# Issuing the blank fill of the expert slots in the sort's program instead of ahead of the node-table stores

**Profile.** The page is one execution under the profiler, slowest core; times in us unless marked ns, Lnnn a source line. Parts: engine busy times, 40 slices in busy tenths (PEclk is TensorE's granted clock), DMA queues, the critical chain, the costliest instruction groups (busy, mean ns, idle before and its releaser), DMA issues. The chain is left out here.

```text
span 3264.0 us, 46694 instructions
## 1 busy us (share of the span) xinstructions
PE 2459.5 (75%) x11793; PEld 1866.2 (57%) x11794; DVE 2032.3 (62%) x3696; ACT 805.1 (25%) x3192; POOL 1927.8 (59%) x1956
## 2 busy tenths in 40 slices
PE   4475666467787777777777777777777778699998
PEld 3332333356666666666666666666555668467665
DVE  4599888856666666666666666666666665234434
ACT  4365444211111111111111111111111133122222
POOL 1276556277777777777777777777777724111111
PEclk8798888788888888888888888888888855799999
DMA  9400000044444444444444444444333443231310
GB/s 271 137 1 1 1 0 1 7 110 109 111 109 111 109 111 109 111 111 110 111 109 111 109 111 109 111 109 108 106 106 106 105 136 121 78 112 66 113 65 8
DMA packets 138291, 305.42 MB, mean 94 GB/s; under 512 B 30205, under 2 KB 65551, under 8 KB 138104
## 3 DMA queue, kind: packets, MB, share of 16 engines
q0 software_dynamic: 82384, 224.79, 25.3%
q1 hardware_dynamic: 48828, 73.56, 7.2%
q10 hardware_dynamic: 7020, 6.40, 0.6%
HBM read 259.69 MB, written 49.89 MB: 95 GB/s over the span
## 5 line engine op out<-in xcount | busy, mean ns | idle before, releaser
L873 POOL DMA_INDIRECT e_rows<-node_table,e_index x1568 | 1485.4, 947 | 472.6 <-issue 435.0
L1073 PE MATMUL ps<-e_msgsb,e_hotsb 128*128 128x260 f32 x3904 | 1032.1, 423 | 2.2
L1073 PEld LDWEIGHTS ps<-e_msgsb,e_hotsb 128*128 128x128 f32 x3904 | 821.7, 217 | 158.6 <-DVE e_msgsb L939 20.3
L939 DVE TENSOR_TENSOR e_msgsb<-e_rows,ps 128x1024 f32<-128x1024 f32 x490 | 574.4, 1213 | 0.3 <-ACT ps L996 0.3
L918 DVE TENSOR_REDUCE e_vals<-ps 128x64 f32<-128x192 f32 x245 | 86.8, 354 | 623.4 <-SPq L847 617.0
L996 ACT ACTIVATE ps<-e_rawsb 128x32 f32<-128x32 f32 x245 | 49.3, 201 | 1618.3 <-DVE e_rawsb L926 1618.3
L1062 PE MATMUL ps<-src_parts,e_hottr 128*128 x1960 | 88.9, 176 | 434.4 <-ACT e_hottr L988 426.8
L1051 PE MATMUL ps<-ident,e_hotsb 128*128 128x128 f32 x1968 | 348.8, 335 | 27.3 <-DVE e_hotsb L907 17.5
L1062 PEld LDWEIGHTS ps<-src_parts,e_hottr 128*128 128x128 bf16 x1960 | 72.8, 98 | 512.7 <-issue 500.9
L907 DVE TENSOR_TENSOR e_hotsb<-iota,ps 128x1024 f32<-128x1024 f32 x247 | 301.5, 1221 | 8.5
L1469 POOL DMA_INDIRECT out_x<-xt_all x64 | 64.9, 1014 | 406.8 <-DVE xt_all L1587 406.8
(11 more groups left out here) (233 smaller groups left out, 3018.4 us busy)
## 6 DMA issues: line engine op xcount, KB each, us to landing
e_rows<-node_table,e_index POOLq DMA_INDIRECT x1568
expert_slots<-blank SPq DMA_DIRECT2D x1, 15677.0 KB
xt_all<-expert_slots SPq DMA_DIRECT2D x7, 1799.0 KB
w_a<-in_L_ffn_w SPq DMA_DIRECT2D x8, 1024.0 KB, 6.5
w_b<-in_L_ffn_w SPq DMA_DIRECT2D x8, 1024.0 KB, 11.0
node_table<-n_row SPq DMA_DIRECT2D x7, 910.0 KB, 4.7
e_xtile<-in_x ACTq DMA_DIRECT2D x48, 128.0 KB
acc<-in_x SPq DMA_DIRECT2D x6, 896.0 KB, 11.4
```

The source lines that it names most:

```text
L873: nc.gpsimd.indirect_dma_start(out=rows[:, at:at + ROW], out_offset=None, in_=m.table, in_offset=bass.IndirectOffsetOnAxis(ap=index[q][:, ...
L939: nc.vector.tensor_tensor(msg[:, buf, t, 0:D].rearrange("p t (h d) -> p t h d", h=HEADS), part[:, t, 0:D].rearrange("p t (h d) -> p t h d" ...
L1073: ins = nc.tensor.matmul(ps_out[buf][:, 0:ROW], hot[:, hot_buf, t * P:(t + 1) * P], msg[:, buf, t, :], start=t == 0, stop=t == GT - 1)
```

**Old kernel.**

| | before |
|---|---|
| median of 3 runs | 3268.39 us (3264.09 to 3268.51) |
| profiled execution, its own time | 3265.66 us |
| its span in the trace | 3264.0 us |
| TensorE busy | 2459.5 us (75%) |
| VectorE busy | 2032.3 us (62%) |
| GpSimd busy | 1927.8 us (59%) |
| ScalarE busy | 805.1 us (25%) |
| mean granted TensorE clock | 0.863 |
| issue `expert_slots<-blank` | one of 15677.0 KB, one of 16.1 KB |
| issues `node_table<-n_row` | 7 of 910.0 KB, median 4.7 us to landing |

**Task.**

```python
xn = _layernorm(x)
x = x + gnn(xn, W, a_l, a_r, src, dst) + mix(xn[None], Wqkv, Wout, bout)[0]
x = x + ffn(_layernorm(x)[None], gate_w, gate_b, w1, b1, w2, b2)[0]

# gnn: softmax over the edges of each source node, 4 heads of 64
h = xn @ W
e = leaky_relu(h_l[row] + h_r[col]); ex = exp(e - m[row])
out = segment_sum(ex / denom[row] * h[col], row)

# mix: 8 heads; k and v are normalised per head
out = q @ (k^T v) / n, then @ Wout^T + bout

# ffn: top-1 of 8 experts, 977 slots for each
buf = zeros((E, C, D)).at[idx, pos].set(x, mode='drop')
y = relu(buf @ w1 + b1) @ w2 + b2, read back by slot, times probability
```

**Change tried.** The two DMAs that fill `expert_slots` leave SyncE's stream of `node_rows`, with their semaphore, and stand at the end of SyncE's stream of `edge_sort`, behind the loads of the mixer's remaining weights. SyncE waits there for their end, so that the fill is complete before `edge_sort` is left. Bytes, source and shape of the fill stay the same.

```diff
-def node_rows(nc, m, x, W, a_l, a_r, slots, src, dst, Wqkv):
+def node_rows(nc, m, x, W, a_l, a_r, src, dst, Wqkv):
...
             sp.dma_start(x_all[0:LAST, (NT - 1) * D:NT * D], x[(NT - 1) * P:NODES, :]).then_inc(x_in[CH - 1], 16)
 
-            sp.dma_start(slots[0:fills * P, :].rearrange("(p a) c -> p a c", p=P),
-                         m.blank[:, :].unsqueeze(1).to_broadcast([P, fills, SLOT])).then_inc(zeroed, 16)
-            left_over = slots.shape[0] - fills * P
-            sp.dma_start(slots[fills * P:, :], m.blank[0:left_over, :]).then_inc(zeroed, 16)
             table = m.table.rearrange("(t p) c -> p t c", p=P)
             for g in range(CH):
                 sp.wait_ge(row_ok, g + 1)
                 sp.dma_start(table[:, g * CT:(g + 1) * CT, :], row[g % 2][:, :, :]).then_inc(row_out[g % 2], 16)
             for q in range(2):
                 sp.wait_ge(row_out[q], 16 * ((CH + 1 - q) // 2))
-            sp.wait_ge(zeroed, 32)
             sp.wait_ge(loaded, 80)
...
-def edge_sort(nc, m, Wqkv, Wout):
+def edge_sort(nc, m, Wqkv, Wout, slots):
...
             sp.wait_ge(w_turned, 4)
             sp.dma_start(wq, Wqkv[0:INNER, :].rearrange("(j p) c -> p j c", p=P)).then_inc(m_in, 16)
             sp.dma_start(wo, Wout.rearrange("(k p) f -> p k f", p=P)).then_inc(m_in, 16)
+
+
+            fills = slots.shape[0] // P
+            sp.dma_start(slots[0:fills * P, :].rearrange("(p a) c -> p a c", p=P),
+                         m.blank[:, :].unsqueeze(1).to_broadcast([P, fills, SLOT])).then_inc(blank_ok, 16)
+            left_over = slots.shape[0] - fills * P
+            sp.dma_start(slots[fills * P:, :], m.blank[0:left_over, :]).then_inc(blank_ok, 16)
+            sp.wait_ge(blank_ok, 32)
```

More of the change, by code:

```diff
@@ L125, in node_rows @@
         x_in = [sem(f"n_x{g}") for g in range(CH)]
-        w_in, a_in, padded, zeroed = sem("n_w"), sem("n_a"), sem("n_pad"), sem("n_zero")
+        w_in, a_in, padded = sem("n_w"), sem("n_a"), sem("n_pad")
         filled, loaded = sem("n_fill"), sem("n_load")
@@ L152, in node_rows @@
         psx, psh, ps_nan = m.ps[0:2], m.ps[2:4], m.ps[4]
-        fills = slots.shape[0] // P
         SQRT_AT = 4
@@ L385, in edge_sort @@
         sb = lambda n, s, d=F32: ctx.enter_context(nc.sbuf_tensor(n, s, d))
-        stage_done, turned = sem("s_stage"), sem("s_turn")
+        stage_done, turned, blank_ok = sem("s_stage"), sem("s_turn"), sem("s_blank")
         keys, src_sb, dst_sb, w_nat = m.keys, m.src_sb, m.dst_sb, m.w_nat
@@ L1677, in gps_layer @@
                     setup_consts(nc, m)
-                    node_rows(nc, m, x, W, a_l, a_r, slots, src, dst, Wqkv)
-                    edge_sort(nc, m, Wqkv, Wout)
+                    node_rows(nc, m, x, W, a_l, a_r, src, dst, Wqkv)
+                    edge_sort(nc, m, Wqkv, Wout, slots)
                 attention_steps(nc, m, x, bout)
```

**Forecast.** The prediction took the node stage to be bound by a queue, not by work. Removing a 41.5 us wait plus 2 us for matmuls gave 3268.4 - 43.5 = 3224.9 us, predicted as 3225 us, range 3216 to 3238 us.

**After the run.** Run time went down by 1.3%.

| | before | after |
|---|---|---|
| median | 3268.45 us (4 runs, 3264.09 to 3268.97) | 3222.98 us (4 runs, 3220.53 to 3227.23) |
| ratio after to before | | 0.9865, 95% interval 0.9851 to 0.9880 |
| profiled execution, its own time | 3265.66 us | 3220.53 us |
| its span | 3264.0 us | 3218.8 us |
| mean granted TensorE clock | 0.863 | 0.866 |

The account below looks back on a forecast made before the run.

Parts of the forecast that it names:

- the first store of node rows waits behind the blank fill: Node stage: first store leaves only at 85.5 us, the third chunk's clearing awaits it, VectorE waits 41.5 us, all on the path.
- the issue of the 15.7 MB holds SyncE for 54.1 us: Node stage, SyncE: issuing the blank fill was said to hold SyncE from 31.3 us for 54.1 us.
- 2 us for matmuls that no longer restart on the low clock: Node stage, TensorE: an estimated further gain of 2 us, beside the 41.5 us wait.
- The sum: Whole kernel: 41.5 us of wait plus 2 us for matmuls, minus 43.5 us, giving 3224.9 us.
- under the sort the fill costs nothing: Sort: a fill of some 70 us ends long before the sort, does not slow VectorE, and gives nothing back.
- strongest way to the slower side: Sort: fill stalls VectorE some 60 to 70 us against 41.5 gained, about 3290 us; held unlikely, slower overall given 0.02.

**Why the prediction was right.**

The prediction was 3225 us, with 0.95 for faster by over 0.2%; measured were 3222.98 us, 45.5 us less than before. Its steps in turn:

- It said that the first store of node rows waits behind the blank fill, the third clearing waits for that store, and VectorE waits 41.5 us for the clearing, all on the path. Right, and this is the main cause of the gain. After the change that wait is gone (the copy starts at 62.7 us with no wait, not at 103.9 us after 41.5 us) and the sort starts at 109.7 us instead of 151.4 us, 41.7 us earlier. That the order of issue alone does this is shown by a kernel whose node stage still issued the fill, only behind the last store and with the small remainder ahead of the large DMA: 3221.35 us, 51.8 us less than the kernel before on the same chip. It is a deadline and not a price per byte: with a quarter of the fill left ahead of the stores the kernel took 3219.25 us, 46.6 us less than the kernel before on its chip, so nothing was lost; with half it took 3237.30 us, with a wait of 16.4 us.
- It said that the issue of the 15.7 MB holds SyncE for 54.1 us. This reading was wrong. The large DMA's own issue takes 3.13 us before and 0.65 us after; the 54.1 us belong to the issue that follows, of a DMA of 16.1 KB. For the sum it made no difference, as the stores stood behind both. It matters elsewhere: with both fill DMAs behind the last store but large before small, the node stage could not end until the small one was issued (57.5 us), and the kernel took 3274.79 us, against 3273.15 us for the kernel before on that chip; with small before large, 3221.35 us.
- It added 2 us for matmuls that no longer restart on the low clock. This is what happened in the place it meant, but not what the node stage gained. The four projection matmuls that followed the stop of 43.6 us took 2.13 us at a granted clock of 0.50; the same four after the change, behind a stop of 2.3 us, took 1.16 us at 1.00, and that chunk became 2.0 us shorter. The next two chunks became 1.5 us longer, one of them with the clock back at 0.54 where it had been 1.00, and the third buffer was filled 0.3 us later. Beyond the wait of 41.5 us the stage gained 0.2 us.
- The sum was 43.5 us. The node stage gave 41.7 us; the remaining 3.5 us of the profile's 45.2 us lie behind it (2.5 us in the sort, 1.5 us in the attention, -0.5 us after it) and are no more than what runs of one kernel differ by (4.9 and 6.7 us). That the total came within 2 us of the forecast is partly luck.
- It said that under the sort the fill costs nothing. Right. VectorE was busy 14.73 to 14.76 of 15 us with the DMA engines full, and the sort took 493.8 us with the fill under it and 496.3 us without. It took 497.5 us in the kernel that issued the fill behind the last store, with the fill under it, and 494.6 and 497.6 us in the two kernels that issued it from GpSimd, with none under it, so what differences there are do not come from the fill. The exchanges of the sort (VectorE's compare-and-swap steps), two groups of 147, took 362.7 us in all before and 362.6 us after, by these lines, the first two before and the last two after:

```profile
L540 DVE TENSOR_TENSOR keys<-keys 128x1024 f32<-128x1024 f32 (+5 forms) x147 | 181.8, 1237 | 4.9
L541 DVE TENSOR_TENSOR keys<-keys 128x1024 f32<-128x1024 f32 (+5 forms) x147 | 180.9, 1231 | 0.0
L542 DVE TENSOR_TENSOR keys<-keys 128x1024 f32<-128x1024 f32 (+5 forms) x147 | 183.4, 1248 | 4.9
L543 DVE TENSOR_TENSOR keys<-keys 128x1024 f32<-128x1024 f32 (+5 forms) x147 | 179.2, 1219 | 0.0
```

- Its strongest way to the slower side was that the fill stalls the sort's code and exchanges, about 3290 us. It did not happen: of each 15 us from 120 to 165 us, with the DMA engines full, VectorE was idle for at most 0.3 us.

Another queue would not have done as well as another place. With the fill issued by GpSimd once all loads had landed, the stores left on time but landed in 23.7 us (median) instead of 4.2, and the kernel took 3240.75 us, only 25.1 us less than the kernel before on the same chip: VectorE's one wait of 41.5 us had become four of 24.4 us in all. Issued by GpSimd ahead of the loads, it took 3270.94 us, against 3273.15 us for the kernel before on that chip: SyncE, which issues loads and stores in order, came to its first store only at 92.2 us.

**What to carry to other kernels.**

A large DMA that nobody needs soon costs through what stands behind it in its queue: look in the trace for the store that leaves late and for the buffer that waits for it, and place the large DMA behind the last transfer with a deadline, in a stage whose engines ask nothing of DMA. Let the large DMA be the last issue of its program, since the issue behind it, even one of 16.1 KB, may hold the engine for most of the transfer (52.4 us here), and a stage of this kernel cannot end while one of its engines is held. A second queue was only half a way out here, as it shared the same DMA engines with the stores (25.1 us gained of some 46).

**What the runs showed of the hardware that was not expected.**

- A DMA of 15.7 MB was issued in 0.65 us, and the 16.1 KB DMA behind it took 52.4 us to issue. When a weight load stood there instead, that load took 50.3 us. The hold depends on what is still in the queue: a store issued some 11 us after half of the fill (7.7 MB) was held for 15.9 us, and one issued as long after a quarter (3.9 MB) was not held.
- GpSimd's issue of the same 15.7 MB took 2.93 us, and its issue of the remainder right behind it 0.75 us, so GpSimd was not held as SyncE was.
- With two queues busy (the fill issued by GpSimd, the stores by SyncE) the DMA engines gave them nearly equal numbers of packets (2144 and 1983 in 40 us) and so bytes in the ratio of the packets' sizes, 4.1 KB to 1.0 KB; in stretches of 4 us the counts are nearer still, as 192 and 192, 198 and 199, 269 and 270. The Trainium skill (DMA: Bandwidth & Descriptors, section Queues, rings and completion order) states that each engine goes round-robin between the queues it has work for, a packet at a time; the trace agrees, by these counts.
- The Trainium skill (DMA: Bandwidth & Descriptors, section Issuing engines are not separate DMA queues) says that DMAs issued from different engines end up on the same 16 DMA engines and interleave, and that issuing from several engines saves only the issue time, usually small beside the transfer. The trace agrees with the first half (a store landed in 23.7 us in place of 4.2). For the second, the issue of 16.1 KB behind the fill held SyncE for 52.4 us, so here the measurement decides, and issue time was not small.
- A long stop cost TensorE its clock and a short one did not always: behind 43.64 us the clock granted was 0.50, behind 2.25 us 1.00, and behind 2.49 us elsewhere in the same stage 0.50 again.
